# A decoder layer: straight copies and more buffers in the front, experts' rows by a table, norms and cross masks on VectorE, head parts in blocks of 128 rows

**Profiler page.** One profiled execution on the slowest core, in us unless ns is written; L12 is line 12 of the kernel. 1 busy time (PEld: TensorE's weight loads), 2 busy tenths in 40 slices (PEclk: granted clock), 3 DMA queues, 4 the chain that ended last, 5 costly groups with the idle time before them and its releaser, 6 DMA issues.

```text
span 1301.1 us, 15466 instructions
## 1 busy us (share of the span) xinstructions
PE 1120.7 (86%) x5002; PEld 542.0 (42%) x5002; DVE 621.5 (48%) x1094; ACT 557.7 (43%) x1161; POOL 607.1 (47%) x494
## 2 busy tenths in 40 slices
PE   6389999999999989999998988988698898671997
PEld 3245444444434434444644434443344453340443
DVE  0156666664545655445455304553464564231454
ACT  0001787775757545544344564442243453210211
POOL 4000666666635646544396664361535363644122
PEclk9676999999999989999998999989898999575998
DMA  8562433443434321354251332313633221116231
GB/s 319 181 172 93 137 119 108 120 142 107 131 120 154 89 57 36 90 181 136 66 166 34 87 118 61 82 58 103 190 99 98 57 50 34 33 43 234 70 110 65
DMA packets 84484, 141.49 MB, mean 109 GB/s; under 512 B 12499, under 2 KB 25427, under 8 KB 84395
## 3 DMA queue, kind: packets, MB, share of 16 engines
q1 hardware_dynamic: 73644, 116.93, 30.2%
q0 software_dynamic: 4544, 14.77, 3.0%
q10 hardware_dynamic: 6208, 8.72, 2.0%
HBM read 89.43 MB, written 51.74 MB: 109 GB/s over the span
## 4 chain that ended last, share of the span: by engine, by line
PE 63%; DMA 11%; DVE 9%; POOL 7%; issue 4%; ACT 3%; SPq 1%; POOLq 0%; DVEq 0%; ACTq 0%
PE ps L1000 10%; PE ps L1041 9%; PE ps L1096 8%; PE ps L1128 7%; PE ps L1019 7%; PE ps L1265 5%; PE ps L1051 4%; POOL area L708 4%; DMA q_sc<-area 4%; DVE m_part L1291 3%; DMA k_sc<-area 3%; PE ps L1005 2%; DMA qst<-q_sc 2%; PE ps L1008 2%; PE ps L1025 1%
## 5 line engine op out<-in xcount | busy, mean ns | idle before, releaser
L708 POOL TENSOR_TENSOR area<-area 128x512 f32<-128x512 f32 x320 | 398.8, 1278 | 391.9 <-PE ps L1041 391.8
L843 ACT ACTIVATE area<-ps 128x512 f32<-128x512 f32 x640 | 346.0, 599 | 250.0 <-PE ps L1019 152.1
L1291 DVE TENSOR_REDUCE m_part<-ps 128x1 f32<-128x512 f32 x512 | 325.4, 683 | 103.1 <-PE ps L1000 100.9
L1000 PE MATMUL ps<-kst,qst 96*128 96x512 f32 x512 | 249.4, 491 | 50.7 <-DVE m_part L1291 36.4
L1019 PE MATMUL ps<-qst,kst 97*128 97x512 f32 x512 | 189.2, 413 | 1.6 <-ACT area L843 1.4
L1000 PEld LDWEIGHTS ps<-kst,qst 96*128 96x128 f32 x512 | 99.9, 196 | 198.1 <-DVE m_part L1291 106.5
L1041 PE MATMUL ps<-area,vall 128*32 128x512 f32 x1280 | 177.4, 627 | 0.0
L1293 DVE TENSOR_REDUCE m_part<-ps 128x2 f32<-128x512 f32 x128 | 85.7, 682 | 76.1 <-PE ps L1008 76.0
L1019 PEld LDWEIGHTS ps<-qst,kst 97*128 97x128 f32 x512 | 98.1, 193 | 40.8 <-ACT area L843 18.4
L1005 PE MATMUL ps<-kst,qst 96*128 96x256 f32 x256 | 76.6, 383 | 36.3 <-DMA qst<-q_sc 11.5
L702 POOL TENSOR_TENSOR atta<-atta,dn 128x512 f32<-128x512 f32 x17 | 21.6, 1270 | 174.5 <-DVE dn L1381 174.5
(11 more groups left out here) (156 smaller groups left out, 1098.5 us busy)
## 6 DMA issues: line engine op xcount, KB each, us to landing
q_sc<-area SPq DMA_DIRECT2D x96, 256.0 KB
qst<-q_sc SPq DMA_DIRECT2D x32, 768.0 KB, 6.2
area<-mask_dram SPq DMA_DIRECT2D x64, 256.0 KB, 3.8
xs_sc<-pc POOLq DMA_DIRECT2D x8, 774.0 KB, 12.5
atta<-xs_sc SPq DMA_DIRECT2D x20, 258.0 KB, 2.7
xres<-x_dram SPq DMA_DIRECT2D x16, 256.0 KB, 4.7
x_sc<-xres SPq DMA_DIRECT2D x16, 256.0 KB, 2.1
xres<-x_sc SPq DMA_DIRECT2D x16, 256.0 KB, 3.0
```

The lines of the kernel that those rows point to most:

```text
L708: nc.gpsimd.tensor_tensor(probs[slot(2 * q)][:, h, :], probs[slot(2 * q)][:, h, :], probs[1][:, h, :], ALU.add).then_inc(s["dadd"], 1)
L843: nc.scalar.activation(probs[slot(n)][:, h, :], ps[:, (4 * n + h) % 3, :], ACT.Exp, scale=SCALE).then_inc(s["exp"], 1)
L1000: last = mm(ps[:, bank, :], qst[0:R, u % 3, h, i * P:(i + 1) * P], kst[0:R, k * S + half * 512:k * S + half * 512 + 512], start=True, stop ...
L1291: nc.vector.reduce_max(m_part[:, n // 2, n % 2:n % 2 + 1], ps[:, bank, :], AX.X).then_inc(s["a_red"], 1)
```

**Timings so far.**

| What | before |
|---|---|
| median of 3 runs (lowest, highest) | 1305.95 us (1303.01, 1307.42) |
| the profiled execution: time / span | 1302.8 / 1301.1 us |
| mean granted TensorE clock | 0.919 |
| busy: TensorE / VectorE / ScalarE / GpSimd | 1120.7 / 621.5 / 557.7 / 607.1 us |
| TensorE busy in 20 to 40, 40 to 60, 60 to 80 us | 9.26, 9.54, 13.21 us of 20 each |
| TensorE busy in 140 to 300, 500 to 700 us | 155.61 of 160, 190.66 of 200 us |
| TensorE busy in 860 to 990, 1060 to 1120 us | 103.33 of 130, 50.98 of 60 us |
| TensorE busy in 1160 to 1180, 1180 to 1200 us | 6.45, 0.00 us of 20 each |
| the zero fill of the experts' scratch | 8 transfers of 774 KB |

**Computes.**

```python
x = _layernorm(x + self_attention(x))                  # 2 x 1024 tokens, D 512, 16 query heads, 4 key/value heads of 32
x = _layernorm(x + cross_attention(x, ctx, mask))      # 16 heads, 2048 context positions
x = _layernorm(x + ffn(x))

# cross attention
scores = jnp.einsum('bhqd,bhkd->bhqk', Q, K) / jnp.sqrt(D)
scores = jnp.where(mask == 1, jnp.float32(-1000000000.0), scores)
attn = jax.nn.softmax(scores, axis=-1)

# ffn: one expert of 8 for each token
probs = jax.nn.softmax(xt @ router_w + router_b, axis=-1)
gate, idx = jnp.max(probs, axis=-1), jnp.argmax(probs, axis=-1)
e_out = (xt @ expert_w[idx]) + expert_b[idx]
y = gate[:, None] * e_out
```

**Patch.** Front: eight pairs of part buffers in place of two; the first keys (one key head) and the first unit's queries are copied from SBUF to SBUF with no trip through DRAM; four more query jobs (3 to 6) move into the front, which also gets five PSUM banks for maxima in place of two. Stores of head parts go to blocks of 128 rows, and loads take three transfers of 32 rows on the partitions. The cross mask of the maxima is added on VectorE in the reduction in place of a matmul. The norms of the last eight rows of tiles move from GpSimd to VectorE. The last pair of probability tiles is summed by TensorE alone. The experts' rows are no longer scattered through a zeroed scratch: a table of slots, made with compares and matmuls, gives the token of each slot, and rows are gathered from the stored activations.

```diff
-FRONT = [("K", 0), ("Q", 0), ("K", 1), ("Q", 1), ("V", 0), ("V", 1), ("Q", 2), ("g", 0), ("g", 1), ("K", 2), ("g", 2), ("g", 3),
-         ("V", 2), ("g", 4), ("g", 5), ("K", 3), ("g", 6), ("g", 7), ("V", 3), ("T", 0), ("g", 8), ("g", 9), ("g", 10), ("g", 11), ("g", 12)]
+FRONT = [("K", 0), ("Q", 0), ("K", 1), ("V", 0), ("Q", 1), ("g", 0), ("V", 1), ("g", 1), ("Q", 2), ("g", 2), ("K", 2), ("g", 3), ("V", 2),
+         ("g", 4), ("K", 3), ("g", 5), ("V", 3), ("g", 6), ("Q", 3), ("g", 7), ("Q", 4), ("g", 8), ("T", 0), ("g", 9), ("Q", 5), ("g", 10),
+         ("Q", 6), ("g", 11), ("g", 12)]
...
-    for v in range(3, 16):
-        put(v - 3, 0, 1, ("Q", v))
+    for v in range(7, 16):
+        put(v - 6, 0, 1, ("Q", v))
...
+def part_buffer(n):
+
+    return n if n < 8 else n % 2
...
-            tile(4 * g + j, BANK_A + j % 2)
+            tile(4 * g + j, (4 * g + j) % 5)
...
-                        sp.dma_start(q_sc[a * 4 * R:(a + 1) * 4 * R, :].rearrange("(h c d) t -> c h d t", c=3, d=DH)[c], src).then_inc(done, 16)
+                        sp.dma_start(q_sc[(3 * a + c) * P:(3 * a + c + 1) * P, :], src).then_inc(done, 16)
...
-                sp.dma_start(qst[0:R, v % 3, :, :].bitcast(F32), q_sc[v * 4 * R:(v + 1) * 4 * R, :].rearrange("(h r) t -> r h t", r=R))\
-                  .then_inc(s[f"q_ld{v % 3}"], 16)
+                for c in range(3):
+                    sp.dma_start(qst[c * DH:(c + 1) * DH, v % 3, :, :].bitcast(F32),
+                                 q_sc[(3 * v + c) * P:(3 * v + c + 1) * P, :].rearrange("(h d) t -> d h t", d=DH)).then_inc(s[f"q_ld{v % 3}"], 16)
...
+            def keys_straight(a):
+
+                sp.wait_ge(s["mi_free"], JOB["K", a] + 1)
+                hi, lo = part_at[part_buffer(HEADNO["K", a])]
+                for c, part in enumerate((hi, lo, hi)):
+                    sp.dma_start(kst32[c * DH:(c + 1) * DH, a * 512:(a + 1) * 512], part[0:DH, :].bitcast(F32)).then_inc(s["k_ld0"], 16)
...
-            for j in range(8):
-                pool.dma_start(xs_sc[j * ZT * P:(j + 1) * ZT * P, :].rearrange("(n p) d -> p n d", p=P),
-                               zeros.rearrange("p (o d) -> p o d", o=1).broadcast_to([P, ZT, ROW])).then_inc(s["f_zero"], 16)
...
-                if n % 2 and n < NSTEP:
+                if n % 2 and n < NSTEP - 1:
                     for h in range(4):
                         pair_sum(n // 2, h)
...
-            for i in range(NT):
-                nc.gpsimd.indirect_dma_start(xs_sc, bass.IndirectOffsetOnAxis(ap=slot_u[:, i:i + 1], axis=0), xty[:, i, :], None)\
-                  .then_inc(s["f_sc"], 16)
+            def gather(n):
+                nc.gpsimd.indirect_dma_start(xs[n % XB], None, x2_sc, bass.IndirectOffsetOnAxis(ap=row_u[:, n:n + 1], axis=0))\
+                  .then_inc(s[f"f_xs{n % XB}"], 16)
...
-                    row = u // 4 % 2 * 4 + 2 * f
-                    last = mm(ps[:, bank, :], neg_ident[:, :], mask0[u // 8 - 2][:, row:row + 2, :].rearrange("p i k -> p (i k)"),
-                              start=False, stop=True, skip_group_check=True)
...
-                    nc.vector.reduce_max(m_part[:, 2 * n:2 * n + 2, 0], ps[:, bank, :].rearrange("p (i k) -> p i k", i=2), AX.X).then_inc(s["a_red"], 1)
+                    for i in range(2):
+                        last = nc.vector.tensor_tensor_reduce(out=ps[:, bank, i * GK:(i + 1) * GK], in0=ps[:, bank, i * GK:(i + 1) * GK],
+                                                              in1=mask0[u // 8 - 2][:, u // 4 % 2 * 4 + n % 2 * 2 + i, :], scale=1.0, scalar=LOWEST,
+                                                              op0=ALU.add, op1=ALU.max, accum_out=m_part[:, 2 * n + i, 0:1])
...
+                if r >= 24:
+                    dve.wait_ge(s["o_rs"], r // 2 + 1)
+                    for i in (r - 1, r):
+                        nc.vector.tensor_scalar(out_row(i), out_row(i), mv[:, i % 4, 0:1], rs[:, i % 4:i % 4 + 1], ALU.subtract, ALU.mult)\
+                          .then_inc(s["o_y"], 1)
...
+            flag(nc.vector.tensor_tensor(past, per_token_n(slotf[:, :], XT + 1), per_tile(iotaX[:, :]).broadcast_to([P, NT, XT + 1]), ALU.is_ge))
+            flag(nc.vector.reduce_sum(tile_1[:, :], past, AX.X))
...
+            for half in range(2):
+                rows = slice(half * 8, half * 8 + 8)
+                nc.vector.tensor_tensor(at_place[:, rows, :], place[:, rows].rearrange("p (i o) -> p i o", o=1).broadcast_to([P, 8, P]),
+                                        per_tile(column).broadcast_to([P, 8, P]), ALU.is_equal).then_inc(s["f_at"], 1)
...
+                    last = mm(ps[:, 6, 0:2 * XT], at_place[:, i, :], at_tile[:, i, :, :].rearrange("p w n -> p (w n)"), start=(i == 0), stop=(i == NT - 1))
```

More of the change, by code:

```diff
@@ L26 @@
 XT = T // P + E - 1
-ZT = -(-XT // 8)
 R = 3 * DH
-ROW = D + 4
 XB, YB = 6, 4
@@ L134, with queries_loaded, keys_loaded @@
 HEADNO = {j: n for n, j in enumerate(HEADS)}
+def part_buffer(n):
+    return n if n < 8 else n % 2
 def stored(n):
-    return 48 * len(range(n % 2, n + 1, 2)) if n >= 0 else 0
+    jobs = [n % 2, *range(8 + n % 2, n + 1, 2)] if n >= 8 else [n]
+    return sum(0 if HEADS[i] == ("Q", 0) else 48 for i in jobs)
+def queries_loaded(v):
+    return 48 * (v // 3 + (v % 3 > 0))
+def keys_loaded(k, n):
+    return 48 * n + 48 + (48 if k == 0 else 0)
 def job_bank(m):
@@ L172, in bank_users @@
         for j in range(4):
-            tile(4 * g + j, BANK_A + j % 2)
+            tile(4 * g + j, (4 * g + j) % 5)
+    front = dict(last)
     for n in range(NSTEP):
@@ L185, in bank_users @@
                 done += 1
-    return bank, prev, job_after, jobs_done
-MAX_BANK, MAX_PREV, JOB_AFTER, JOBS_DONE = bank_users()
+    return bank, prev, job_after, jobs_done, front
+MAX_BANK, MAX_PREV, JOB_AFTER, JOBS_DONE, FRONT_LAST = bank_users()
 BLOCK_STEP = begin(23)
@@ L242, in decoder_layer @@
         att = atta[:, 2048:].rearrange("p (r t) -> p r t", r=8)
-        xty = sb("xty", [P, NT, ROW])
-        xt = [xty[:, 4 * t:4 * t + 4, :].rearrange("p i n -> p (i n)")[:, 0:2048].rearrange("p (k t) -> p k t", k=KC) for t in range(4)]
+        xty = sb("xty", [P, NT, D])
+        xt = [xty[:, 4 * t:4 * t + 4, :] for t in range(4)]
         qst = sb("qst", [P, 3, 4, 512], F32R)
@@ L336, in dense_flags, with ring_free @@
             return [eng.value_load(tbl[0:1, b:b + 1], min_val=0, max_val=1) for b in range(B)]
+        def ring_free(eng, n):
+            if n < 8:
+                return
+            last = 0 if n == 8 else 1 if n == 9 else n - 2
+            if last == 1:
+                for h in range(4):
+                    eng.wait_ge(s[f"q0_h{h}"], 48)
+            else:
+                eng.wait_ge(s[f"st{part_buffer(last)}"], stored(last))
+            if last == 0:
+                eng.wait_ge(s["k_ld0"], 96)
         def residual(job):
@@ L341, in out_row @@
         def out_row(r):
-            return xres[:, r % 4, :] if r < 16 else xty[:, r - 16, 0:D]
+            return xres[:, r % 4, :] if r < 16 else xty[:, r - 16, :]
         @block.sync
@@ L369, in stores_done @@
                 n = HEADNO[job]
-                sp.wait_ge(s[f"st{n % 2}"], stored(n))
+                sp.wait_ge(s[f"st{part_buffer(n)}"], stored(n))
             def load_queries(v):
@@ L375, in load_queries @@
                     sp.wait_ge(s["sc"], 4 * begin(v - 2))
-                sp.dma_start(qst[0:R, v % 3, :, :].bitcast(F32), q_sc[v * 4 * R:(v + 1) * 4 * R, :].rearrange("(h r) t -> r h t", r=R))\
-                  .then_inc(s[f"q_ld{v % 3}"], 16)
+                for c in range(3):
+                    sp.dma_start(qst[c * DH:(c + 1) * DH, v % 3, :, :].bitcast(F32),
+                                 q_sc[(3 * v + c) * P:(3 * v + c + 1) * P, :].rearrange("(h d) t -> d h t", d=DH)).then_inc(s[f"q_ld{v % 3}"], 16)
             def load_keys(b, k):
-                sp.dma_start(kst32[0:R, k * S:(k + 1) * S], k_sc[(b * HKV + k) * R:(b * HKV + k + 1) * R, :]).then_inc(s[f"k_ld{k}"], 16)
+                for c in range(3):
+                    row = (3 * b + c) * P + k * DH
+                    sp.dma_start(kst32[c * DH:(c + 1) * DH, k * S:(k + 1) * S], k_sc[row:row + DH, :]).then_inc(s[f"k_ld{k}"], 16)
             def load_cross_keys(b, k):
@@ L439, in _ @@
             sp.dma_start(eb_in, eb).then_inc(s["f_ebs"], 16)
-            store_head(("K", 2))
-            store_head(("K", 3))
+            for job in (("K", 2), ("K", 3)):
+                store_head(job)
+            for n in range(4):
+                load_mask(n)
+            for job in (("Q", 3), ("Q", 4), ("Q", 5), ("Q", 6)):
+                store_head(job)
+            sp.wait_ge(s["mi_mm"], JOB["V", 3] + 1)
+            sp.dma_start(xwq, xwqT.rearrange("(k p) n -> p k n", p=P)).then_inc(s["w_xq"], 16)
             sp.wait_ge(s["f_ebs"], 18)
@@ L444, in _ @@
                 sp.dma_start(eb_sc[part * E:(part + 1) * E, :], src[0:E, :]).then_inc(s["f_ebd"], 16)
[L445 to L448, removed]
```

(107 more changed lines are left out.)

137 lines of the change are left out of this document (77 added, 60 removed).

**Outcome.** Run time went down by 8.6%.

The changed kernel takes 1192.59 us (median of 4 runs, 1190.7 to 1193.79) against 1304.48 us before: a ratio of 0.914, 95% interval 0.9115 to 0.9165, so 112 us less.

A forecast was written before the change was run, and what follows sets the result against it. TensorE bounds the head-group and expert loops; transfers, GpSimd and VectorE limit the front, cross turns and routing. Terms 17 + 12 + 12 + 8 + 8 + 12 = 69 us, with shorter last sums 74: 1306 - 74 = 1232 us, range 1200 to 1262.

The forecast's parts named there:

- The step that failed: Head parts stored in plain 128-row blocks land faster than 11.6 us in the middle: 12 us gained for two such waits.
- The front's gain: Front: first maxima about 27 us earlier, but its end only about 17 us earlier, as TensorE gets four more query jobs.
- Query jobs out of the loop: Head-group loop: four query jobs leave it, at 3.45 us each on the chain, 14 us, taken as 12 us gained.
- Cross masks: Cross part: mask matmul leaves TensorE, VectorE's reduction becomes two half-size operations with an add; VectorE idles there: 8 us gained.
- Norms on VectorE: End: norms of the last rows, two pairs in sequence at 4.14 us each on GpSimd, move to VectorE: about 8 us gained.
- Shorter last sums: Last sums: a little more gain, taking the total from 69 to 74 us.
- Routing by a table: Before the experts: a table of perhaps 6 us and a gather of some 4 us replace scatters and loads: 12 us gained.
- The way to the other side: Cross masks: each half-size masked reduction costs as much as the whole; VectorE gains 87 us, kernel 1327 us; slower 0.03.

**Why the prediction was right in direction and 39 us too high.**

- **Main cause of the gain.** Head parts are stored as blocks of 128 rows. The old store looped over four heads outermost and kept the DMA engines busy to 0.26 at 100 to 102 GB/s; the new one lets them reach 1.08 and 361 GB/s. With the old layout put back alone, the changed kernel took 1267.5 us in place of 1192.6 (75 us lost); with the new layout alone, the kernel before took 1255.2 us in place of 1305.4 (50 us won). Changing only the loop order of the store, with rows and load left old, won 46 of those 75 us back.
- **The step that failed.** The forecast gave the new layout 12 us, for two waits of some 11.6 us in the middle of the kernel, and nothing in the front, whose 17 us it gave to straight copies, more buffers and the missing zero fill. With the old layout put back in the changed kernel, its profiled execution lost 73 us: 40.4 in the front, 12.3 in the self-attention steps, 20.7 in the cross steps. The forecast priced the layout by the waits where such a store stood on the chain, not by the rate at which all of them move. The store rate also bounds the front: with eight part buffers (where a head's parts stand until they are stored) and the old layout, eight heads of 786 KB must be stored before the front's last query job can use a buffer, 6.3 MB, 62 us at 102 GB/s. The clue stood in the trace of the kernel before: while its chain waited 11.6 us for a store at 900 us, the DMA engines were busy to 0.26 and moved 100 GB/s.
- **The front's gain was put down to the wrong part.** The forecast said that copying the first keys and queries straight, with more buffers and no zero fill, starts the maxima 27 us earlier. They start 36 us earlier (63.8 to 27.7 us). But with the trip through DRAM put back, only 7.7 us were lost; and with straight copies but old stores the maxima still start at 26.7 us while the front ends at 124.0 us, as before (123.4). An early start was worth nothing there, as a later store held the buffers.
- **A part left out of the sum.** The maxima of the front rotate over five PSUM banks in place of two. With two banks put back the kernel took 1216.4 us: 24 us lost, all in the front, since TensorE waits after two tiles while VectorE, in order, waits for TensorE's projection. The forecast charged the front ten microseconds for four more query jobs and ended it 17 us earlier; it ends 39.9 us earlier, with those jobs, because TensorE is busy 50.9 of 54 us from 28 to 82 us at a mean granted clock of 0.96. Before it was 71.0 of 105 us from 20 to 125 us at 0.73, thus about half of the time at the lower of its two levels (1.2 GHz), with stretches in which it did nothing (31 to 38 us: no matmul, 0.51).
- **Query jobs out of the loop: right.** 12 us forecast; the four units that lost one are 16.2 us shorter together. It is a shift, not a saving: a query job takes 3.43 to 3.45 us on the chain of the new front too, which is nearly full.
- **Cross masks: 4 to 7 of the 8 us.** With the mask matmul put back on TensorE 7.2 us were lost, but in the trace only about 4 of them after the masks come into use. A masked tile takes VectorE some 0.9 us in place of 0.69; it had the room.
- **Norms on VectorE: too high.** 8 us forecast; from the last output projection to the routing's first matmul it is 28.1 us after and 30.6 before. Shorter last sums, given 5 us, brought 5.9 us up to that projection.
- **Routing by a table: nearly.** 12 us forecast; from that first routing matmul to the first expert it is 23.6 us in place of 33.2, 9.6 us. The table took 12 us, not 6: 32 small matmuls alone spread over 7 us.
- **The way to the other side did not come.** Each half-size masked reduction would have had to cost the 0.68 us of the whole one; two of them take some 0.9 us, since the second starts 0.35 to 0.38 us after the first.

The gains are not additive: the layout is worth 50 us alone and 75 us with the rest in place. Straight copies, eight buffers, five banks and no zero fill together, with the old layout, ended the front no earlier than the kernel before (124.0 and 123.4 us), though with four query jobs more in it. What the zero fill and the eight buffers are worth alone was not tried. Nor were norms and table, whose figures are differences of two traces. When the old rows were kept and only the loop order changed, 28 of the 75 us stayed lost; SyncE's issuing of four times as many stores stands on the chain there, and whether the old load of 96 rows has a part in it is open.

**What to carry to other kernels.**

Before pricing a transfer by the wait it causes, read its rate: a busy share of 0.26 beside 100 GB/s, where the same trace shows 0.96 and 360 GB/s elsewhere, was here the sign that the access pattern and not the memory set the time, and that every transfer of that kind was slow, also those that hid. Make the outermost loop of both sides many rows long (here 128, not four heads), but don't buy it with four times as many issues. And buffers, banks and early starts in this front paid only once the stores behind them drained fast enough: divide the front's bytes by the rate first.

**What the runs showed of the hardware that was not expected.**

- Stores whose outermost loop is four heads moved at 100 to 102 GB/s, busy share 0.26, in four stretches read (at 31 and 902 us of the kernel before, at 45 and 105 us of the changed kernel with the old layout put back).
- While such stores queue, SyncE's own issue of one can take about 2.4 us (2.43, 2.24, 2.50, 2.47 from 94 to 104 us in the changed kernel with the old layout) in place of a median of 0.43 us in the changed kernel: the slow stores also hold back what stands behind them in SyncE's program.
- A store of 32 rows of 2 KB lands after a median of 1.7 us, one of 128 rows after 2.5 us: a quarter of the bytes saves a third of the time, while each issue costs SyncE 0.43 us either way.
- A masked maximum of 256 columns on VectorE takes 0.45 us and 0.14 us for the accumulator, but a pair of them takes some 0.9 us, as the next one starts 0.35 to 0.38 us after the first.
